# Level experts: the second product as three single-pass products of split rows and weights

### Which function is being tuned?

```python
D_MODEL = 256
DFF = 1024
TOP_K = 2
EXPERTS_PER_LEVEL = (4, 8)

def _moe_level(x, Wr, W1, b1, W2, b2, k):
    probs = jax.nn.softmax(jnp.einsum('bsd,de->bse', x, Wr), axis=-1)
    _, top_idx = jax.lax.top_k(probs, k)
    ...
    h = jax.nn.relu(jnp.einsum('bsed,edf->bsef', xm, W1) + b1)
    y = jnp.einsum('bsef,efd->bsed', h, W2) + b2
    return jnp.sum(y * probs[..., None], axis=2)
```

### What was edited?

W2 and the hidden rows are each split in the loop into a high part (ScalarE's copy into the type float32r) and a low part (VectorE's difference), and each product becomes three: high x high, low x high, high x low. The hidden rows before the split now have one buffer. The next load of W2 waits for the split of the old one in place of the product.

```diff
-        h = s.sb("h", [P, 2, FT, P])
+        h = s.sb("h", [P, FT, P])
+        h_hi, h_lo = (s.sb(n, [P, 2, FT, P], F32R) for n in ("h_hi", "h_lo"))
+        w2_hi, w2_lo = (s.sb(n, [P, FT, D], F32R) for n in ("w2_hi", "w2_lo"))
...
-                        sync.wait_ge(second_done, W1_PARTS * (i - 1) + c + 1)
+                        sync.wait_ge(w_lo_done, W1_PARTS * (i - 1) + c + 1)
                         load_second(i, c)
...
-                pe.wait_ge(h_act, i + 1)
-                pe.wait_ge(h_dve, i + 1)
                 for t in range(FT):
+                    if t % 4 == 0:
+                        pe.wait_ge(h_lo_done, 2 * i + t // 4 + 1)
                     if t % step == 0:
-                        pe.wait_ge(w2_loaded[t // step], 16 * (i + 1))
-                    last = nc.tensor.matmul(row[i % 2][:, 0:D], h[:, i % 2, t, :], w2[:, t, :], start=(t == 0), stop=(t == FT - 1))
+                        pe.wait_ge(w_lo_done, W1_PARTS * i + t // step + 1)
+                    last = split_products(nc, row[i % 2][:, 0:D], (h_hi[:, i % 2, t, :], h_lo[:, i % 2, t, :]),
+                                          (w2_hi[:, t, :], w2_lo[:, t, :]), t == 0, t == FT - 1)
...
-            if i >= 2:
-                eng.wait_ge(second_done, W1_PARTS * (i - 1))
+            if i:
+                eng.wait_ge(h_lo_done, 2 * i)
...
+            def weights_high(i, c):
+                act.wait_ge(w2_loaded[c], 16 * (i + 1))
+                if i:
+                    act.wait_ge(second_done, W1_PARTS * (i - 1) + c + 1)
+                at = slice(c * step, (c + 1) * step)
+                nc.scalar.activation(w2_hi[:, at, :], w2[:, at, :], ACT.Copy).then_inc(w_hi_done, 1)
+
+            def hidden_high(i, half):
+                if half:
+                    act.wait_ge(h_dve, i + 1)
+                else:
+                    act.wait_ge(h_act, i + 1)
+                if i >= 2:
+                    act.wait_ge(second_done, W1_PARTS * (i - 1))
+                at = slice(4 * half, 4 * half + 4)
+                nc.scalar.activation(h_hi[:, i % 2, at, :], h[:, at, :], ACT.Copy).then_inc(h_hi_done, 1)
...
+            for i in range(tiles + 1):
                 if i + 1 < tiles:
                     keep_rows(i + 1)
+                if i:
+                    for c in range(W1_PARTS):
+                        weights_high(i - 1, c)
+                if i < tiles:
+                    ...
+                    last.then_inc(h_act, 1)
+                    hidden_high(i, 0)
+                    hidden_high(i, 1)
...
+            def weights_low(i, c):
+                dve.wait_ge(w_hi_done, W1_PARTS * i + c + 1)
+                at = slice(c * step, (c + 1) * step)
+                nc.vector.tensor_tensor(w2_lo[:, at, :], w2[:, at, :], w2_hi[:, at, :], ALU.subtract).then_inc(w_lo_done, 1)
+
+            def hidden_low(i, half):
+                dve.wait_ge(h_hi_done, 2 * i + half + 1)
+                at = slice(4 * half, 4 * half + 4)
+                nc.vector.tensor_tensor(h_lo[:, i % 2, at, :], h[:, at, :], h_hi[:, i % 2, at, :], ALU.subtract)\
+                    .then_inc(h_lo_done, 1)
+
+            for i in range(tiles + 1):
+                if i:
+                    for c in range(W1_PARTS):
+                        weights_low(i - 1, c)
+                if i < tiles:
+                    ...
+                    last.then_inc(h_dve, 1)
+                    hidden_low(i, 0)
+                    hidden_low(i, 1)
                 if i:
                     result(i - 1)
```

More of the change, by code:

```diff
@@ L1687, in stage_hidden_tiles @@
         h_act, h_dve, y_done = s.sem("h_act"), s.sem("h_dve"), s.sem("y_done")
+        h_hi_done, h_lo_done, w_hi_done, w_lo_done = (s.sem(n) for n in ("h_hi_done", "h_lo_done", "w_hi_done", "w_lo_done"))
         back = Returns(nc, g, s, plan, acc, b2_dram, add, pads=True)
@@ L1824, in keep_rows @@
                     .then_inc(turned_read, 1)
+            def weights_high(i, c):
[13 more added lines that the diff above has]
+                nc.scalar.activation(h_hi[:, i % 2, at, :], h[:, at, :], ACT.Copy).then_inc(h_hi_done, 1)
             keep_rows(0)
-            for i in range(tiles):
+            for i in range(tiles + 1):
                 if i + 1 < tiles:
                     keep_rows(i + 1)
[L1830 to L1835, removed]
+                if i:
+                    for c in range(W1_PARTS):
+                        weights_high(i - 1, c)
+                if i < tiles:
+                    act.wait_ge(first_done, W1_PARTS * i + W1_PARTS // 2)
+                    free_hidden(act, i)
+                    for f in range(4):
+                        last = nc.scalar.activation(h[:, f, :], wide[2 * (i % 2)][:, f * P:(f + 1) * P], ACT.Relu,
+                                                    bias=b1[:, i % 3, f:f + 1])
+                    last.then_inc(h_act, 1)
+                    hidden_high(i, 0)
+                    hidden_high(i, 1)
         @block.vector
@@ L1843, in result @@
                 nc.vector.tensor_copy(y[:, i % 2, :], row[i % 2][:, 0:D]).then_inc(y_done, 1)
[L1845 to L1851, removed]
+            def weights_low(i, c):
[12 more added lines that the diff above has]
+                if i < tiles:
+                    dve.wait_ge(first_done, W1_PARTS * (i + 1))
+                    free_hidden(dve, i)
+                    for f in range(4):
+                        last = nc.vector.tensor_scalar(h[:, 4 + f, :], wide[2 * (i % 2) + 1][:, f * P:(f + 1) * P],
+                                                       b1[:, i % 3, 4 + f:5 + f], 0.0, ALU.add, ALU.max)
+                    last.then_inc(h_dve, 1)
+                    hidden_low(i, 0)
+                    hidden_low(i, 1)
                 if i:
                     result(i - 1)
-            result(tiles - 1)
             back.mix(dve, wide + turned + row)
```

### What does the profiler show before the change?

One profiled execution on the slowest core, in us unless ns is written; L12 is line 12 of the kernel. 1 busy time (PEld: TensorE's weight loads), 2 busy tenths in 40 slices (PEclk: granted clock), 3 DMA queues, 4 the chain that ended last, 5 costly groups with the idle time before them and its releaser, 6 DMA issues. The chain is left out here.

```text
span 3005.0 us, 52688 instructions
## 1 busy us (share of the span) xinstructions
PE 2405.0 (80%) x18555; PEld 2004.3 (67%) x18555; DVE 1550.8 (52%) x3102; ACT 1152.6 (38%) x2239; POOL 500.1 (17%) x812
## 2 busy tenths in 40 slices
PE   6989599769977849974877999999999999963356
PEld 4868489769956734764865777777777777753344
DVE  3646522232236751144435777777777777742355
ACT  3333222112213321132214666666666666624433
POOL 0000022122202100600001122222222222210043
PEclk9999799779988969976998999999999999976678
DMA  5000023134341121411764231334244452012144
GB/s 137 1 1 1 24 88 94 54 99 150 93 104 56 47 92 48 129 53 42 277 255 130 80 101 37 101 99 137 60 138 136 115 146 68 26 47 53 57 130 137
DMA packets 136392, 273.54 MB, mean 91 GB/s; under 512 B 33667, under 2 KB 70569, under 8 KB 133061
## 3 DMA queue, kind: packets, MB, share of 16 engines
q1 hardware_dynamic: 117332, 217.49, 23.2%
q0 software_dynamic: 18800, 52.69, 6.7%
HBM read 466.52 MB, written 65.74 MB: 177 GB/s over the span
## 5 line engine op out<-in xcount | busy, mean ns | idle before, releaser
L2244 PE MATMUL tx_ring<-g_ident,tx_p 128*128 128x128 f32 x2552 | 401.3, 284 | 51.1 <-DVE tx_p_t L2489 20.8
L2244 PEld LDWEIGHTS tx_ring<-g_ident,tx_p 128*128 128x128 f32 x2552 | 286.8, 142 | 162.8 <-DVE tx_p_t L2489 57.7
L2482 DVE TENSOR_REDUCE tx_neg_max<-tx_scores 128x1 f32<-128x1354 f32 x232 | 361.5, 1559 | 16.2 <-PE tx_scores L2232 16.2
L2378 ACT ACTIVATE tx_p<-tx_scores,tx_neg_max 128x1354 f32<-128x1354 f32 x232 | 322.4, 1390 | 87.9 <-DVE tx_neg_max L2482 85.2
L2489 DVE COPY tx_p_t<-tx_ring 128x512 f32<-128x512 f32 x464 | 301.5, 680 | 46.6 <-PE tx_ring L2244 46.6
L2385 ACT ACTIVATE tx_p_t<-tx_ring 128x384 f32<-128x384 f32 x232 | 113.1, 488 | 269.9 <-PE tx_ring L2244 266.2
L2232 PE MATMUL tx_scores<-tx_keys,tx_queries 96*128 96x512 f32 (+1 forms) x696 | 202.7, 400 | 15.7 <-DMA tx_queries<-tx_q_hi 11.2
L2284 PE MATMUL tx_ring<-tx_p_t,tx_values 128*32 128x128 f32 x5104 | 152.0, 274 | 18.7 <-ACT tx_p_t L2385 17.9
L2284 PEld LDWEIGHTS tx_ring<-tx_p_t,tx_values 128*32 128x32 f32 x5104 | 135.9, 110 | 29.8 <-ACT tx_p_t L2385 29.0
L2232 PEld LDWEIGHTS tx_scores<-tx_keys,tx_queries 96*128 96x128 f32 x696 | 115.7, 193 | 26.6 <-issue 16.1
L192 PE MATMUL ln_turned<-g_ident,g_xn 128*128 128x128 f32 x176 | 39.2, 407 | 117.6 <-DVE g_xn L179 117.6
(11 more groups left out here) (961 smaller groups left out, 5189.9 us busy)
## 6 DMA issues: line engine op xcount, KB each, us to landing
tx_keys<-expert_keys SPq DMA_DIRECT2D x696, 169.5 KB
lv1e_w<-in_L_ffn_W SPq DMA_DIRECT2D x232, 256.0 KB
tx_w<-in_L_ffn_W SPq DMA_DIRECT2D x58, 1024.0 KB
lv0e_w<-in_L_ffn_W SPq DMA_DIRECT2D x200, 256.0 KB
tx_values<-expert_values SPq DMA_DIRECT2D x58, 704.0 KB
tx_rows<-in_L_ffn_rows SPq DMA_DIRECT2D x29, 640.0 KB, 3.9
g_adj_t<-in_adj_t POOLq DMA_DIRECT2D x3, 3872.0 KB, 22.1
expert_values<-kv_v SPq DMA_DIRECT2D x8, 1408.0 KB, 5.7
```

Of the source, the lines that this page charges most:

```text
L2244: last = nc.tensor.transpose(ring[u % 2][:, (t - t0) * P:(t - t0 + 1) * P], p[n % 2][:, t * P:(t + 1) * P], g.ident[:])
L2378: nc.scalar.activation(p[n % 2][:, 0:N], sc[n % 2][:, 0:N], ACT.Exp, bias=neg_max[:, n % 4:n % 4 + 1], accum_out=row_sum[:, i % 2, hd:hd + ...
L2482: nc.vector.tensor_reduce(neg_max[:, n % 4:n % 4 + 1], sc[n % 2][:, 0:N], AX_X, ALU.max, negate=True)\
```

### What were the times without the change?

| | |
|---|---|
| median of 3 runs | 3034.55 us (3026.4 to 3037.34) |
| profiled execution, its own time | 3007.01 us |
| its span in the trace | 3005.0 us |
| granted TensorE clock over the span | 0.904 |
| level 0 tiles, 388.6 to 561.7 us: PE, DVE, ACT busy | 173.10, 37.23, 34.67 us |
| level 1 tiles, 640.4 to 843.1 us: PE, DVE, ACT busy | 202.29, 43.43, 40.77 us |
| granted clock in both stretches | 1.00 |
| bias load lv1e_b, 4 KB, issue to landing | 1.8 us (median) |

### What was predicted before the run?

TensorE was taken to set the pace, at 7.25 us a tile before and 6.50 after. 3034.5 us less 40 for the faster second product plus 12 given back made about 3007 us, range 2988 to 3038.

### Did it help?

Run time stayed within half a per cent, down by 0.18%.

The changed kernel takes 3027.27 us (median of 18 runs, 3022.84 to 3037.02), the kernel before 3033.38 us (18 runs beside it). The ratio is 0.9982, 95% interval 0.9975 to 0.9989: 6 us faster, where 27 were forecast. The profiled executions do not show this difference. The one before was an unusually short one (3005.0 us of span, though the median before is 3033; its granted clock over the span was 0.904), and the one after was among the longer ones (3032.3 us of span, clock 0.896).

The account below looks back on a forecast made before the run.

Parts of the forecast that it names:

- 12 us given back: 5 us for the weight-buffer ring, 0.5 to 1 us per change of expert, plus uncovered splits at both stage ends.
- TensorE sets the pace, and the splits hide behind it: Expert tiles: ScalarE about 4.9 and VectorE about 5.4 us a tile, under 6.5; split weights ready before TensorE wants them.
- A tile saves 0.75 us, 40 us in all: Second product: 24 single-pass products take 2.87 us instead of 3.62, period 6.50 us, over 25 + 29 tiles.
- The ring over the single weight buffer: Relu, weight issues, landing, splits, relu: 6.6 us with 1.8 us landing, against a 6.50 us period; 5 us allowed.
- A change of expert costs 0.5 to 1 us: Expert tiles: 0.5 to 1 us for each of some ten changes of expert, where 1 MB has to arrive.
- The strongest way to a slower kernel: Weight loads, skipped or real, landing after about 3.5 us: ring 8.3 us, 54 tiles lose 1 us each, about 3090 us.

### Why was the prediction right in its direction and wrong in its size?

The forecast was 3007 us, 27 us less than before: 40 us gained by a faster second product (the multiplication by W2), less 12 us given back. The kernel became 6 us faster (3033.38 to 3027.27 us, ratio 0.9982, interval 0.9975 to 0.9989). The main cause of the missing gain is the weight load at a change of expert. Its first reader is now ScalarE's split of W2, near the start of a tile and ahead of its relu and its splits of the hidden rows, while before it was TensorE's second product 3 us later; SyncE still issues it at the same place, behind the W1 chunks and the bias load. With every tile on one expert, so that all later weight loads are skipped, the kernel took 3008.52 us, and the 47 regular tiles (those between the start and the end of each level) 314.4 us instead of 337.6. With only the W2 issues moved forward, in between the W1 chunks, it took 3013.26 us, and the regular tiles 321.1. With these and a gather one tile earlier it took 3006.23 us, and the regular tiles 314.1. The kernel before took 3039.58 us beside these runs, so the last is 1.0% less than before.

Point by point:

- **TensorE sets the pace, and the splits hide behind it.** Right where no load comes late. With both delays removed (earlier W2 issues, earlier gather) a tile takes 6.67 us, with ScalarE 4.8 and VectorE 5.4 us busy (100.5 and 113.0 us in 21 tiles, forecast 4.9 and 5.4). The six splits of a tile cost no time by themselves: the run on one expert does them all and has TensorE busy without a gap at level 1. But the prediction also had the split weights ready before TensorE wants them, and at changes of expert they were not: TensorE waited nine times for low weights in the regular tiles of level 1, 4.6 us in all.
- **A tile saves 0.75 us, 40 us in all.** This term was too large. It set the recorded 3.62 us of the old second product against 24 starts at 0.119 us, 2.87 us. But 3.62 runs to the end of the last matmul, which overlaps the next tile's first transpose; from start to next turn the old product took 3.46 us (720.20 to 723.66 us), the new one 2.95. The stretch from the turn to the second product shrank from 3.79 to 3.72 us, so the tile went from 7.25 to 6.67 us: 0.58 us, 31 us over 54 tiles. The run with earlier W2 issues and earlier gathers is 33 us faster than before, with an interval of 27 to 37 us that holds this sum.
- **The ring over the single weight buffer costs 0.1 us in every tile.** The ring runs from VectorE's relu over the issues of W2, their landing and the splits back to the relu. Wrong in kind. It took 1.8 us, the landing of a real 4 KB load (the trace of the kernel before has a median of 1.7), for a skipped one. Skipped loads cost nothing that can be seen: in the run on one expert, where all are skipped, the 26 regular tiles of level 1 take 6.667 us each. The ring closes only when the load is real, and then ScalarE gets the first chunk 4.0 us after the first issue and the last two 7.6 us after it, in the longest tile.
- **A change of expert costs 0.5 to 1 us.** This is the step that failed most. There are three changes at level 0 and seven at level 1; the regular tiles lost 24 us, about 2.4 us for each. The sum counted the wait for the data alone. It left out that ScalarE and VectorE work in a fixed order, so that the wait is passed on to the relu, the splits of the hidden rows and the copy of the result, and from there to the scatter and the gather. Giving the gather one more tile of lead, with the weight loads as they were, made the regular tiles 9.7 us shorter. It also left out that the shorter tile cuts the gather's time from issue to need from 5.1 to 4.5 us: with the W2 loads issued earlier, gathers issued at their usual time still came late for 3.9 us in all, one of them landing after 5.9 us.
- **The strongest way to a slower kernel,** a landing over 3.5 us that every tile waits on, did not come about: the landing was that long, 4.0 us, but only at changes of expert.

The 12 us allowed for give-back were thus 24, and the 40 us to gain were 31: 31 - 24 leaves 7, and 6 were measured. That these agree so well is partly luck: the 24 us are those of the 47 regular tiles alone, and the starts and ends of the levels were not isolated. Nor was how much of the late arrival is due to the W1 chunks that travel at the same time (2 MB in all at a change), or how much the loads slow a gather.

### What carries over to other kernels?

When a new step is put between a load and its old reader, ask when the new step wants the data, not when the old one did: here the reader moved 3 us forward, the issue did not, and a slack of 5.2 us became a wait of 2.2. When a tile gets shorter, every transfer with a fixed time to land loses margin, also one that the change does not touch. Compare a group of pipelined matmuls from its first start to the start of what follows, not by its recorded length. And a wait on an engine that has spare time still costs where its fixed order holds back a copy that releases a scatter and a gather.

### What did the runs show of the hardware?

GpSimd's issue of an indirect gather became longer when VectorE was already in a subtraction with two inputs in SBUF: 0.97 us in the kernel before and at 708.13 us after, where VectorE stood idle from 706.57 to 709.60 us, but 1.49 us at 718.98 us and 1.31 us in the undisturbed tiles, beside the subtractions that split the weights. The longer ones ended about 0.84 us after the subtraction that was running at their start: that of 718.98 us ended at 720.47, the subtractions (2.49 us from 717.14 on) at 719.63. A subtraction that began behind the gather's start did not lengthen it: at 732.73 us the issue took 0.97 us, though one began 0.6 us later. The Trainium skill, "SBUF — State Buffer", section "Who interferes with whom", states that a VectorE instruction with both inputs in SBUF contends with GpSimd's reads for a shared pair of ports. The traces agree (0.97 against 1.31 and 1.49 us), though no run left out the subtractions alone. The 0.3 us cost nothing at level 1 of the run on one expert, where TensorE has no gap; where a gather comes late they are part of its 4.5 us.

A single-pass matmul with 256 moving columns started every 0.12 us at a granted clock of 1.00, in the expert tiles as in the key and value stage. The Trainium skill, "FP8 and Floating Point Precision", section "TensorE Precision Notes", counts four passes for true float32. The trace of before is near that: eight products in 3.46 us are 0.43 us each, 3.6 times the 0.12 us of one pass.
